# Side work of ended batches and late splits dealt out anew in a fused attention and top-2 expert kernel

## The edit

- Late splits: the first subtraction goes to GpSimd (behind its first selection of steps 0 to 3), the copy to the mid part to ScalarE (behind its third exponential, one step later), the second subtraction stays on VectorE one step later.
- Choice of two experts: split in two pieces, behind the normalization and behind the last row maximum of step k = 2. Ranks stay in the middle of step k = 3, places go to its end. Shares go from VectorE to GpSimd.
- Row scatters of an ended batch are spaced one at a time, beginning at the end of step k = 3.
- Some bookkeeping of the tile lists and a TensorE count come one step later.
- Results lie in `chosen_scratch` so that the four tokens of a partition are neighbours (token = 4p + t in a batch's part instead of 128t + p), which makes the read-backs contiguous in each partition.

```diff
@@ layout of the chosen results
-    chosen = chosen_scratch.rearrange("(j t p) c -> j p t c", j=2, p=P)
+    chosen = chosen_scratch.rearrange("(j b p t) c -> j b p t c", j=2, b=B, p=P)
@@ SyncE
-                sp.wait_ge(mid_out[s], b + 1)
+                sp.wait_ge(*((mid_out[s], b + 1) if b < 2 else (late_mid, 2 * (b - 2) + s + 1)))
...
             for g in range(2, 4):
+                store_maxrows(g)
                 load_parts(2, g - 2)
+            for g in range(4, 6):
                 store_maxrows(g)
-            for g in range(4, 6):
                 load_parts(3, g - 4)
-                store_maxrows(g)
...
-                    sp.dma_start(back(b, j), chosen[j, :, b * TB:(b + 1) * TB, :]).then_inc(back_loaded[b], 16)
+                    sp.dma_start(back(b, j), chosen[j, b]).then_inc(back_loaded[b], 16)
@@ GpSimd
-            pool.iota(numbers[:, :, :], pattern=[[TOKENS, 2], [P, NT]], base=0, channel_multiplier=1)
+            pool.iota(numbers[:, :, :].rearrange("p j (b t) -> p j b t", b=B), pattern=[[TOKENS, 2], [T, B], [1, TB]], base=0,
+                      channel_multiplier=TB)
...
+            def late_rests(n):
+                b, s = 2 + n // 2, n % 2
+                pool.wait_ge(qk_out, n + 1)
+                pool.tensor_tensor(qk[:, b - 2, s, :], qk[:, b - 2, s, :], parts[b][:, s, 0, :], ALU.subtract).then_inc(late_rest, 1)
...
                 if n == 0:
                     pool.wait_ge(place_ready, b + 1)
                     pool.wait_ge(numbered, b + 1)
+                    pool.wait_ge(gates_done, b + 1)
...
+            def gates(b):
+                first, second = (rows[:, b % 2, j, :, C + 1] for j in range(2))
+                if b < B - 1:
+                    pool.wait_ge(egap_ready, b + 1)
+                else:
+                    pool.wait_ge(gap_ready, B)
+                    pool.tensor_tensor(egap[:, :], euler[:, :], gap[:, :], ALU.pow).then_inc(egap_ready, 1)
+                    pool.wait_ge(egap_ready, B)
+                pool.tensor_scalar(gap[:, :], egap[:, :], 1.0, None, ALU.add).then_inc(gate_chain, 1)
+                pool.wait_ge(gate_chain, 2 * b + 1)
+                pool.tensor_tensor(first, gap[:, :], minus_one[:, :], ALU.pow).then_inc(gate_chain, 1)
+                pool.wait_ge(gate_chain, 2 * b + 2)
+                pool.tensor_tensor(second, first, egap[:, :], ALU.mult).then_inc(gates_done, 1)
@@ GpSimd, steps of one group (the third and the fourth)
             def third_step(g):
                 b = g // 4 - 2
                 select(g, 0)
+                if g < 4:
+                    late_rests(2)
                 select(g, 1)
                 select(g, 2)
                 if b >= 0:
                     scatter_rows(b, 6)
-                    scatter_rows(b, 7)
                 select(g, 3)
                 split_max(g + 2)
+                if b >= 0:
+                    scatter_rows(b, 7)
...
             def fourth_step(g):
                 select(g, 0)
+                if g < 4:
+                    late_rests(3)
                 if g >= 4:
-                    scatter_rows(g // 4 - 1, 0)
-                    scatter_rows(g // 4 - 1, 1)
+                    gates(g // 4 - 1)
                 select(g, 1)
                 select(g, 2)
                 select(g, 3)
                 split_max(g + 2)
-                if g < 4:
+                if g >= 4:
+                    scatter_rows(g // 4 - 1, 0)
+                else:
                     add_bias(0)
@@ ScalarE
+            def copy_mid(n):
+                b, s = 2 + n // 2, n % 2
+                act.wait_ge(late_rest, n + 1)
+                act.activation(parts[b][:, s, 1, :], qk[:, b - 2, s, :], ACT.Copy).then_inc(late_mid, 1)
...
                 exp(g, 2)
+                if 1 <= g <= 4:
+                    copy_mid(g - 1)
@@ VectorE
             def split(b, s, out):
                 high, mid, low = (parts[b][:, s, e, :] for e in range(PARTS))
                 dve.wait_ge(high_out[s], b + 1)
-                if b < 2:
-                    dve.scalar_tensor_tensor(out=out, in0=slot[2 * b][:, s * T:(s + 1) * T], scalar=bqk[:, s:s + 1], in1=high,
-                                             op0=ALU.add, op1=ALU.subtract).then_inc(split_rest, 1)
-                else:
-                    dve.wait_ge(qk_out, 2 * (b - 2) + s + 1)
-                    dve.tensor_tensor(out, qk[:, b - 2, s, :], high, ALU.subtract).then_inc(split_rest, 1)
+                dve.scalar_tensor_tensor(out=out, in0=slot[2 * b][:, s * T:(s + 1) * T], scalar=bqk[:, s:s + 1], in1=high,
+                                         op0=ALU.add, op1=ALU.subtract).then_inc(split_rest, 1)
...
+            def late_lows(n):
+                b, s = 2 + n // 2, n % 2
+                dve.wait_ge(late_mid, n + 1)
+                dve.tensor_tensor(parts[b][:, s, 2, :], qk[:, b - 2, s, :], parts[b][:, s, 1, :], ALU.subtract).then_inc(low_out[s], 1)
...
-            def gates(b):
-                dve.wait_ge(egap_ready, b + 1)
-                link(dve.tensor_scalar(gap[:, :], egap[:, :], 1.0, None, ALU.add))
-                link(dve.reciprocal(gap[:, :], gap[:, :]))
-                dve.tensor_copy(rows[:, b % 2, 0, :, C + 1], gap[:, :])
-                dve.tensor_tensor(rows[:, b % 2, 1, :, C + 1], gap[:, :], egap[:, :], ALU.mult)
-
-            def place_rows(b):
+            def rank_rows(b):
                 dve.wait_ge(prefix_full, b + 1)
...
                 last.then_inc(prefix_read, 1)
+
+            def place_rows(b):
                 dve.wait_ge(prefix_read, b + 1)
@@ VectorE, one step
                     if u == NU - 1 and g >= 1:
-                        if k == 2 and b >= 0:
+                        if k == 2 and b >= 0 and not scores:
                             choose(b)
                         normalize(g - 1)
                         if k == 1 and b >= 0:
                             shift_mean(b)
+                        if k == 2 and b >= 0 and scores:
+                            choose_two(b)
+                        if k == 3 and b >= 0 and scores:
+                            place_rows(b)
                     if scores:
                         row_max(g + 2, u)
...
+                    if u == NU - 1 and k == 2 and b >= 0 and scores:
+                        mark_chosen(b)
                     if u == 1 and k == 3 and b >= 0 and scores:
-                        gates(b)
-                        place_rows(b)
-                    if u == 3 and g < 4:
-                        if g >= 1:
-                            dve.wait_ge(low_out[(g - 1) % 2], 2 + (g + 1) // 2)
-                        split(2 + g // 2, g % 2, late_rest)
+                        rank_rows(b)
+                    if u == 3 and 1 <= g <= 4:
+                        late_lows(g - 1)
@@ VectorE, behind the steps (lists_stopped taken out of tables)
             tables(0)
             step(G - 2)
-            gates(B - 2)
+            lists_stopped(0)
+            rank_rows(B - 2)
             place_rows(B - 2)
             tables(1)
             step(G - 1)
+            lists_stopped(1)
             old_tiles()
@@ TensorE: count_before(B - 2) moved from the end of the next-to-last step into the last one, behind scores_k(g, 1)
-                pe.wait_ge(y_done, g)
-                count_before(b)
...
+                pe.wait_ge(y_done, g - 1)
+                count_before(b)
```

More of the change, by code:

```diff
@@ L237, in causal_attention_then_top2_experts @@
         qk = up_back[:, 0:4 * T].rearrange("p (b s t) -> p b s t", b=2, s=2)
-        late_rest = up_back[:, 4 * T:5 * T]
         taken = [0]
@@ L285, in causal_attention_then_top2_experts @@
         split_rest, values_out = sem("split_rest"), sem("values_out")
+        late_rest, late_mid = sem("late_rest"), sem("late_mid")
         high_out, mid_out, low_out = ([sem(f"{part}_out{s}") for s in range(2)] for part in ("high", "mid", "low"))
@@ L482, in _ @@
             for j in range(2):
-                sp.dma_start(back(B - 1, j, 0, TB // 2), chosen[j, :, (B - 1) * TB:B * TB - TB // 2, :]).then_inc(back_loaded[B - 1], 16)
+                sp.dma_start(back(B - 1, j, 0, TB // 2), chosen[j, B - 1, :, 0:TB // 2]).then_inc(back_loaded[B - 1], 16)
             for b in range(B - 1):
@@ L624, in first_step @@
                 if b >= 0:
-                    scatter_rows(b, 2)
+                    scatter_rows(b, 1)
                 select(g, 0)
+                if g == 0:
+                    late_rests(0)
                 select(g, 1)
@@ L629, in first_step @@
                 if b >= 0:
-                    scatter_rows(b, 3)
+                    scatter_rows(b, 2)
                 select(g, 3)
@@ L633, in first_step @@
                 if b >= 0:
-                    scatter_rows(b, 4)
+                    scatter_rows(b, 3)
                 if g == 0:
@@ L640, in second_step @@
                 if b >= 0:
-                    scatter_rows(b, 5)
+                    scatter_rows(b, 4)
                 select(g, 0)
```

(14 more changed lines are left out.)

## The program it belongs to

```python
# x: (4, 512, 128); attention: 16 heads of 8, causal; experts: 8, top 2, hidden 352
x = _layernorm(x + attention(x), axis=-1)     # attention ends in a projection; low-rank terms are folded into the weights
scores = jnp.einsum('btd,de->bte', x, router_w)
probs = jax.nn.softmax(scores, axis=-1)
routing_weights, routing_idx = jax.lax.top_k(probs, 2)
routing_weights = routing_weights / jnp.sum(routing_weights, axis=-1, keepdims=True)
# for the two experts of a token: down(silu(gate(x)) * up(x)), summed with the routing weights
x = _layernorm(x + experts(x, routing_idx, routing_weights), axis=-1)
```

## Where the time went without the edit

| | |
|---|---|
| time, median of 3 | 295.37 us (295.1 to 296.13) |
| the profiled execution's own time | 294.57 us |
| its span | 292.8 us |
| TensorE (PE) busy | 244.6 us, 84% |
| VectorE (DVE) busy | 218.4 us, 75% |
| ScalarE (ACT) busy | 160.8 us, 55% |
| GpSimd (POOL) busy | 171.2 us, 58% |
| VectorE busy from 25 to 75 us | 46.99 of 50 us |
| VectorE busy from 75 to 175 us | 87.0 of 100 us |
| TensorE busy from 210 to 275 us | 60.94 of 65 us |

### Its profile

How to read it: one execution, slowest core, us unless ns; L and a number is a source line. 1 busy time by engine, 2 the same in 40 slices (tenths; PEclk the granted TensorE clock), 3 DMA queues, 4 the chain that set the end, 5 groups by cost and what they waited for, 6 DMA issues and landing times.

```text
span 292.8 us, 7079 instructions
## 1 busy us (share of the span) xinstructions
PE 244.6 (84%) x2286; PEld 142.9 (49%) x2286; DVE 218.4 (75%) x572; ACT 160.8 (55%) x276; POOL 171.2 (58%) x307
## 2 busy tenths in 40 slices
PE   4978768988999799898898989989989999999200
PEld 3454422332444334343343437777767778877100
DVE  6377999999898988989789965668945555554960
ACT  3644567666777677875769693523323333333170
POOL 7708836566453776738768653785655555433750
PEclk9989999999999999999999999999999999999755
DMA  6399013344021032320320032113433331035052
GB/s 166 79 219 201 10 41 92 97 111 109 4 75 55 27 102 87 97 76 22 104 86 22 23 73 75 45 40 101 143 101 90 100 93 36 30 109 133 4 143 72
DMA packets 32835, 24.09 MB, mean 82 GB/s; under 512 B 5652, under 2 KB 31735, under 8 KB 32776
## 3 DMA queue, kind: packets, MB, share of 16 engines
q1 hardware_dynamic: 28016, 18.15, 23.9%
q0 software_dynamic: 2624, 4.47, 5.0%
q10 hardware_dynamic: 2160, 1.02, 1.4%
HBM read 10.56 MB, written 6.80 MB: 59 GB/s over the span
## 4 chain that ended last, share of the span: by engine, by line
PE 46%; DVE 22%; issue 9%; SPq 7%; DMA 7%; ACT 4%; POOL 3%; POOLq 0%; DVEq 0%; ACTq 0%
DVE negm L1012 12%; PE slot L1682 11%; PE pvo L1436 6%; PE pvo L1698 6%; PE slot L1418 4%; PE slot L1690 3%; PE slot L1398 3%; PE slot L1391 2%; SPq L361 2%; ACT Pt L875 2%; DMA Ks<-early 2%; PE misc L1444 1%; SPq L439 1%; POOL rows_scratch L616 1%; DMA Ks<-chosen_scratch 1%
## 5 line engine op out<-in xcount | busy, mean ns | idle before, releaser
L1012 DVE TENSOR_REDUCE negm<-slot 128x2 f32<-128x1024 f32 (+2 forms) x96 | 96.1, 1042 | 13.5 <-PE slot L1398 12.9
L875 ACT ACTIVATE Pt<-slot 128x1024 f32<-128x1024 f32 (+1 forms) x96 | 80.7, 881 | 28.9 <-PE slot L1418 28.9
L718 POOL DMA_INDIRECT chosen_scratch<-Ks,Qs x39 | 38.4, 984 | 33.9 <-ACT Ks L926 27.4
L590 POOL TENSOR_SCALAR_AFFINE_SELECT Pt<-Pt 128x512 f32<-128x512 f32 x56 | 35.7, 648 | 34.4 <-ACT Pt L875 34.3
L1682 PE MATMUL slot<-GUW,Pt 128*128 x156 | 52.8, 461 | 0.0
L1436 PE MATMUL pvo<-Pt,V 128*9 128x128 f32 (+3 forms) x512 | 46.3, 435 | 1.8 <-POOL Pt L590 1.8
L616 POOL DMA_INDIRECT rows_scratch<-rows,place x32 | 32.0, 999 | 19.3 <-issue 5.1
L1243 DVE COPY Pt<-slot 128x256 f32<-128x256 f32 x39 | 16.6, 425 | 33.1 <-PE slot L1690 32.2
L926 ACT ACTIVATE Ks<-pvo,Qs 128x128 f32<-128x128 f32 x39 | 14.3, 367 | 44.5 <-PE pvo L1698 44.5
L1418 PE MATMUL slot<-Qs,Ks 64*128 64x512 bf16 (+3 forms) x256 | 31.4, 301 | 7.7 <-DVE negm L1012 7.7
L1698 PE MATMUL pvo<-DW,Pt 128*128 (+1 forms) x234 | 32.6, 275 | 0.7 <-ACT Ks L926 0.7
(11 more groups left out here) (229 smaller groups left out, 367.5 us busy)
## 6 DMA issues: line engine op xcount, KB each, us to landing
Qs<-rows_scratch SPq DMA_DIRECT2D x39, 65.0 KB, 2.0
Qs<-early SPq DMA_DIRECT2D x12, 128.0 KB, 3.7
Qs<-DW SPq DMA_DIRECT2D x12, 128.0 KB, 2.4
Ks<-DW SPq DMA_DIRECT2D x12, 128.0 KB, 2.4
GUW<-in_L_ffn_gate_proj_dram SPq DMA_DIRECT2D x8, 176.0 KB, 2.4
GUW<-in_L_ffn_up_proj_dram SPq DMA_DIRECT2D x8, 176.0 KB, 2.5
Ks<-early SPq DMA_DIRECT2D x9, 128.0 KB, 3.3
rows_scratch<-fill SPq DMA_DIRECT2D x8, 130.0 KB
```

Of the source, the lines that this page charges most:

```text
L590: pool.affine_select(out=v, in_=v, compare_op=ALU.is_ge, fill=0.0, base=0, pattern=[[0, HQ], [1, P]], channel_multiplier=-1).then_inc(sele ...
L718: pool.indirect_dma_start(chosen_scratch, bass.IndirectOffsetOnAxis(xg[:, j, C:C + 1].bitcast(U32), 0), ys[:, j, :], None, bounds_check=2 ...
L875: act.activation(p_view(g % 2, kb)[:, h0:h0 + heads, :].rearrange("p (c a) q -> p a c q", a=2), t_view(u, k_slot(g, u)), ACT.Exp, scale=SC ...
L1012: dve.tensor_reduce(negm[:, g % 2, :, h0 // 2:(h0 + heads) // 2, qb], s_view(u, q_slot(g, u)), AX_X, ALU.max, negate=True).then_inc(max_do ...
```

## Forecast, written ahead of the run

VectorE's row maxima were taken to set the pace until 175 us, with TensorE waiting for them. Savings of 0.5 + 2.2 + 0.7 + 0.5 = 3.9 us led from 295.4 to 291.5 us, range 287.8 to 294.6.

## On the chip

Run time went down by 1.2%.

The changed kernel took 291.81 us (median of 4 runs, 291.65 to 292.22) beside 295.38 us before (295.1 to 296.13); the ratio is 0.9877, 95% interval 0.9857 to 0.9898. On another chip it took 291.75 us beside 294.60 us, ratio 0.9895 (0.9849 to 0.994). The two profiled executions are closer together than the first medians: spans 292.8 and 290.5 us, 2.3 us apart.

A forecast was written before the change was run, and what follows sets the result against it.

The forecast's parts named there:

- late splits taken off VectorE: First attention steps: moving the split work from between VectorE's row maxima was to save about 0.5 us in all.
- the first step: First step with a late split: freed of 1.8 us, of which TensorE takes back some 0.6 us.
- each of the next three: Three steps after the first late split: 0.3 us less each, VectorE's remaining third ending near 58.5 instead of 58.82.
- the fifth: Fifth of the early steps: gets about 1.0 us of split work that it did not have.
- GpSimd's subtraction: Early steps, 512 columns: somewhat less than the four additions' 1.70 us, and holds up the second selection; delay not sized.
- The price of the hand-over: Early steps: VectorE stands from 57.1 to 57.85 for ScalarE's copy, then works 0.68 us.
- Shares, choice, places and scatters of ended batches: Steps handling ended batches: regrouping this work was to save 2.2 us over two batches.
- TensorE's waits: Ended batches: waits of 0.55 and 0.83 us for selections behind two row scatters, which now go singly.
- The last two attention steps: End of attention: lists and counts leave the chain, 0.7 us less.
- The read-back at the end: Kernel's end: last results come back in 3.84 us; pieces twice as long were to save 0.5 us.
- The way to the other side: Hand-over stalls maxima and selections 1.2 us in each of five steps, ended-batch work breaks even: 297.5 us; slower 0.11.

## Looking back

### Why the prediction was right, and where its sum was not

The forecast was 3.9 us less and the measurement 3.57 us less, and the direction and the main mechanism were right: the first steps were paced by VectorE. That the total came so close is luck, though: the terms of the sum were wrong in both directions and cancelled. (Where distances are given below: TensorE transposes the row maxima once in each of the 16 steps, and the time from one such start to the next measures a step.)

- The main cause: late splits taken off VectorE. VectorE set the pace in the first steps, and 1.8 us of split stood between two of its row maxima in each of four steps. With only these splits dealt to GpSimd, ScalarE and VectorE, and all else as before but the order of SyncE's loads, attention took 142.79 instead of 144.58 us: 1.79 of the 2.14 us that the whole change took from it. The prediction gave this term only 0.5 us. Its account of VectorE was right, and every step came out a little better than foreseen: the first step fell by 1.28 us (1.2 foreseen), each of the next three by 0.41 to 0.44 (0.3 foreseen), the fifth grew by 0.81 (1.0 foreseen, though a wait of 0.75 us and 0.68 us of work make 1.4), together 1.76 instead of 1.1 us. The step that failed is GpSimd's subtraction, which was to hold up the second selection: the prediction gives no price for it, but it is presumably the 0.6 us between the 1.1 us of its steps and its 0.5 us. The subtraction took 1.16 us, from 54.80 to 55.96, while that selection became due only at 57.13, with GpSimd idle in between; it cost nothing.
- The price of the hand-over. VectorE waited 0.66 us per step for ScalarE's copy, close to the 0.75 us foreseen (from 57.1 to 57.85 in the trace of before). With VectorE's subtraction one maximum later and nothing else changed, the four steps shrank by 0.55 to 0.80 us, 2.70 us together beside 2.6 us of such waits, and the kernel took 288.79 instead of 291.75 us. So this wait stood fully in the length of attention.
- Shares, choice, places and scatters of ended batches: 2.2 us foreseen, 0.96 us found. The terms that the prediction names add up to 1.6 us a batch (1.2 of which half returns, 0.55 and 0.83 of TensorE's waits, less 0.4), so 3.2 us for two; it does not say why it counts 2.2. In the step that had held the choice and the start of the shares the distance rose, from 9.84 to 10.00 us in the first batch and from 10.04 to 10.20 in the second. VectorE now stood 0.6 us where it used to choose, the marking of the chosen experts moved behind the last maximum, and TensorE waited 0.73 us for the next one; that ate what the shares had freed there. In the step behind it the distance fell, by 0.91 and 1.07 us, and for two different reasons. In the second batch a selection no longer stood behind two scatters, and TensorE's 0.83 us wait for it went, as forecast. In the first batch TensorE had waited for no selection: there it had waited 0.87 us for a row maximum behind the shares and places, and that wait went. The rows that the forecast rests on show the second batch alone. One step later again the distance grew, by 0.27 and 0.45 us, where TensorE waited 0.21 and 0.38 us for a selection behind the scatters moved there. The failed step is the sum over separate savings, without the idle time that the moved work had been filling. With this work and that of the next point alone regrouped, attention took 144.17 instead of 144.58 us; the shares of the single moves are read from the traces, and no run separates them.
- The last two attention steps: 0.7 us less was forecast, 0.58 us more was found between the last transpose of maxima and the experts' start (12.75 instead of 12.17 us). TensorE no longer stopped for the count of the third batch's choices, but got it done only at 165.9; VectorE stood 2.17 us, its tables of the experts' tiles ended later, and TensorE then stood 0.35 us before the first gathered rows and 0.91 us before the second, the latter for VectorE's copy. With the count alone back in its old place, attention was 0.87 us shorter and the time 290.59 us; against the kernel before, 0.29 us of the forecast 0.7 us then came. The failed step is that a wait taken off TensorE was booked as a gain without asking who needs the count.
- The read-back at the end: 0.5 us less was forecast from a 3.84 us transfer. Between the two traces it did fall to 3.25 us, but with the layout alone it took 4.15 us and the kernel 294.90 beside 294.65 us; with the old layout it also took 2.97 and 2.99 us. The 3.84 us were one draw out of a spread, not a price; the term of 0.5 us rests on nothing that a run showed.
- What remains open: attention explains 2.14 us of the 3.57. The two profiled executions lie 2.3 us apart: 2.14 from attention and 0.59 from the last read-back, less 0.4 for a later start of attention and longer experts. Measured again on another chip, the unaltered changed kernel was 2.85 us faster, with an interval from 1.8 to 4.4 us. Over the eight profiled executions of all kernels tried, the first transpose of maxima started at 29.22 to 31.16 us, the time from the experts' start to the last read-back was 101.9 to 102.9 us, and that read-back took 2.95 to 4.15 us, with no order that follows the changes. No run shows that the change moved any of it.
- The way to the other side, stalls of 1.2 us in each of five steps, did not come: the stall was 0.66 us in each of four steps, GpSimd's selections were not held up, and what left VectorE was larger.

### What to carry to other kernels

When work in a saturated engine's queue is split over three engines, ask for each hand-over when the partner can be done, and put the last piece behind that moment: here one position in VectorE's order was worth 2.7 us, more than the dealing out itself. Before moving small work, look at what it was filling: work in an engine's idle time is free, and an item moved out of the way of one engine (the count) can be the start of another's chain. A single duration of a DRAM round trip from one trace should not carry a term of half a microsecond.

### What the runs showed of the hardware

Small VectorE operations were longer in places where GpSimd was at work. In the changed kernel a row scatter (on GpSimd from 167.17 to 168.25) and the bias additions of the last batch (from 168.29 to 170.03) run beside the list tables: four operations took 0.48, 0.43, 0.54 and 0.37 us, from 167.52 on, beside 0.16, 0.22, 0.23 and 0.23 us in the kernel before, whose timeline of VectorE reads:

```profile
168.87 0.16 DVE L1120 TENSOR_TENSOR left<-finish,starts 128x8 f32<-128x8 f32 x1
169.06 0.22 DVE L1124 TENSOR_TENSOR early<-lower,left 128x64 f32<-128x64 f32 x1
169.32 0.22 DVE L1126 TENSOR_REDUCE ends<-early 128x8 f32<-128x64 f32 x1
169.58 0.23 DVE L1134 TENSOR_TENSOR early<-tile_no,ends 128x64 f32<-128x64 f32 x1
169.84 0.23 DVE L1135 TENSOR_TENSOR early<-early,to_next 128x64 f32<-128x64 f32 x1
170.10 0.22 DVE L1139 TENSOR_REDUCE expert_f<-early 128x8 f32<-128x64 f32 x1
```

Together that is 1.0 us on the chain of tables; the reductions between them kept their 0.22 us. With the count back in its old place the additions began at 167.75 and other operations of the same tables were the long ones, among them two with one input (0.39 and 0.33 us beside 0.17 and 0.17 before). For the operations with two inputs beside the additions this agrees with the Trainium skill, SBUF — State Buffer, "Who interferes with whom": a VectorE instruction with two inputs in SBUF contends with a GpSimd instruction that reads SBUF, while a tensor_reduce does not. The 0.48 us operation, however, lay beside the scatter alone, and in the kernel before the first two of these operations lay beside a scatter too (168.50 to 169.47) and kept their 0.16 and 0.22 us; so the additions do not account for all of it. That this cause and no other stretched the rest was not tried by itself.

GpSimd's subtraction over 128 x 512 took 1.16 us in one instruction, beside 1.70 us for the same number of elements in four instructions of 128 x 128; VectorE took 0.68 us for it. A power over 128 x 4 took GpSimd 1.05 us. Spans on GpSimd are rough in these profiles.
